# One user transpose per group, and the layer inputs rounded in three pieces

**Profile.** The page is one execution under the profiler, slowest core; times in us unless marked ns, Lnnn a source line. Parts: engine busy times, 40 slices in busy tenths (PEclk is TensorE's granted clock), DMA queues, the critical chain, the costliest instruction groups (busy, mean ns, idle before and its releaser), DMA issues.

```text
span 85.3 us, 1423 instructions
## 1 busy us (share of the span) xinstructions
PE 80.0 (94%) x451; PEld 66.3 (78%) x451; DVE 57.6 (68%) x151; ACT 52.5 (62%) x174; POOL 40.4 (47%) x57
## 2 busy tenths in 40 slices
PE   4999979999999999999999999999999999999920
PEld 1357668879889977997899878987898879878910
DVE  1714997996699999985558653985199423086751
ACT  1717658868886598972846464795479545980210
POOL 3476000577787787778778789930022040041200
PEclk9999999999999999999999999999999999999999
DMA  0999999999999999772200010000000000000000
GB/s 4 276 293 307 268 246 194 391 398 407 266 233 141 80 39 31 24 19 9 9 1 1 1 1 1 0 0 0 8 0 0 0 4 0 4 0 0 0 0 8
DMA packets 5353, 7.81 MB, mean 92 GB/s; under 512 B 1633, under 2 KB 2145, under 8 KB 5346
## 3 DMA queue, kind: packets, MB, share of 16 engines
q1 hardware_dynamic: 4320, 7.18, 24.9%
q0 software_dynamic: 1024, 0.54, 19.1%
q10 hardware_dynamic: 2, 0.00, 0.0%
HBM read 7.71 MB, written 0.02 MB: 91 GB/s over the span
## 4 chain that ended last, share of the span: by engine, by line
PE 94%; DVE 2%; ACT 1%; issue 1%; ACTq 0%; DVEq 0%
PE ps_l L836 14%; PE ps_l L838 14%; PE ps_l L839 14%; PE ps_l L883 6%; PE ps_h L791 4%; PE ps_h L792 4%; PE ps_h L798 4%; PE ps_h L799 4%; PE ps_h L802 4%; PE ps_xa L770 2%; PE ps_l L852 2%; PE ps_l L862 2%; PE ps_l L856 2%; PE ps_xa L783 2%; PE ps_xa L763 2%; PE ps_fm L823 2%
## 5 line engine op out<-in xcount | busy, mean ns | idle before, releaser
L301 POOL DMA_INDIRECT user_rows<-user_emb,emb_idx x16 | 15.6, 975 | 13.8 <-DMA w_raw<-w 7.5
L836 PE MATMUL ps_l<-w_hi,h_hi 128*128 128x512 f32 x52 | 21.2, 407 | 0.0
L838 PE MATMUL ps_l<-w_lo,h_hi 128*128 128x512 f32 x52 | 20.5, 395 | 0.0
L839 PE MATMUL ps_l<-w_hi,h_lo 128*128 128x512 f32 x52 | 20.5, 394 | 0.0
L313 POOL DMA_INDIRECT fm_rows<-fm_user,fm_idx x16 | 15.2, 950 | 4.9 <-issue 4.9
L597 DVE SCALAR_TENSOR_TENSOR dot_sink<-ps_l,w_diff 128x512 f32<-128x512 f32 x13 | 8.9, 689 | 12.0 <-PE ps_l L839 12.0
L839 PEld LDWEIGHTS ps_l<-w_hi,h_lo 128*128 128x128 f32 x52 | 9.8, 188 | 2.4
L836 PEld LDWEIGHTS ps_l<-w_hi,h_hi 128*128 128x128 f32 x52 | 9.8, 188 | 1.9 <-issue 0.2
L321 POOL TENSOR_TENSOR fm_rest<-fm_small,user_rows 128x128 f32<-128x128 f32 x8 | 4.0, 496 | 15.1 <-ACT face_scaled L378 10.6
L838 PEld LDWEIGHTS ps_l<-w_lo,h_hi 128*128 128x128 f32 x52 | 9.8, 188 | 1.7
L417 ACT ACTIVATE ps_l<-out_b 128x512 f32<-128x512 f32 x15 | 9.0, 601 | 3.3 <-DVE dot_sink L597 3.3
(11 more groups left out here) (146 smaller groups left out, 169.7 us busy)
## 6 DMA issues: line engine op xcount, KB each, us to landing
vis_in<-visual SPq DMA_DIRECT2D x8, 256.0 KB, 8.1
lookup_in<-lookup_inputs SPq DMA_DIRECT2D x8, 256.0 KB, 9.2
w_raw<-w SPq DMA_DIRECT2D x4, 256.0 KB, 7.3
out_b<-out_rows SPq DMA_DIRECT2D x1, 768.0 KB, 8.0
fold_w_sb<-fold_w SPq DMA_DIRECT2D x1, 512.0 KB, 3.6
user_rows<-user_emb,emb_idx POOLq DMA_INDIRECT x16, 8.7
w_raw<-hidden_w SPq DMA_DIRECT2D x1, 256.0 KB, 4.9
fm_rows<-fm_user,fm_idx POOLq DMA_INDIRECT x16, 3.7
```

Source lines behind the costliest of these rows:

```text
L301: nc.gpsimd.indirect_dma_start(out=user_rows[:, t, :], out_offset=None, in_=user_emb, in_offset=bass.IndirectOffsetOnAxis(ap=emb_idx[:, t: ...
L836: nc.tensor.matmul(o, hi, r(w2_hi[:, k, :]), start=(k == 0 and tile < ADDED_TILES), stop=False, skip_group_check=True)
L838: nc.tensor.matmul(o, hi, r(w2_lo[:, k, :]), start=False, stop=False, skip_group_check=True)
L839: last = nc.tensor.matmul(o, r(h_lo[:, parity, k, tc]), r(w2_hi[:, k, :]), start=False, stop=(k == KT - 1), skip_group_check=True)
```

**Timings so far.**

| | before |
|---|---|
| median of 3 runs | 88.13 us (86.99 to 88.85) |
| the profiled execution | 87.08 us, its span 85.3 us |
| TensorE matmul (PE) busy | 80.0 us, 94% of the span |
| VectorE (DVE) busy | 57.6 us, 68% |
| ScalarE (ACT) busy | 52.5 us, 62% |
| GpSimd (POOL) busy | 40.4 us, 47% |
| DVE busy, 20 to 30 us / 30 to 40 us / 40 to 50 us | 8.85 / 9.00 / 6.11 us |
| chain that ended last | PE 94%, DVE 2%, ACT 1% |

**Computes.**

```python
embeddings = concatenate([user, hour, face], axis=1)      # 5 x 64
vis = visual @ visu_w.T + visu_b                          # 256 -> 64
x = concatenate([embeddings, vis], axis=1)                # 384
x = relu(x @ w1.T + b1)                                   # 512
x = relu(x @ w2.T + b2)                                   # 512
x = x @ w3.T + b3                                         # 2
return softmax(fm + x, axis=1)
```

**Patch.** The user rows of both tiles of a group are transposed by one matmul of 128 columns instead of two of 64. Its result has the users of the first tile in partitions 0 to 63 and those of the second in 64 to 127, over 128 columns. The visual sum is written to SBUF (vis_sum). The inputs are rounded in three pieces: the visual part as soon as it is summed, then the users of either tile, read from their half of the partitions. The remainder is taken in the same three pieces. The transpose waits for the visual sum instead of the copy of its half, the one for group 2 goes behind the second block of layer 2 instead of the first, and for group 1 the copy and the sum of the projection stand one place earlier in the queues of ScalarE and VectorE.

```diff
-        def inputs_of(g):
+        def users_of(g):
 
-            return xa_bank(g)[:, GROUP:2 * GROUP]
+            return xa_bank(g)[:, GROUP:GROUP + P]
+
+        def user_part(x, parity, t):
+
+            return x[0:EMB, parity, t * P:(t + 1) * P]
...
             def inputs_hi(g, parity):
+                act.wait_ge(vis_summed, g + 1)
+                nc.scalar.activation(r(xa_hi[EMB:P, parity, :]), vis_sum[EMB:P, :], ACT.Identity,
+                                     bias=visb[EMB:P, :]).then_inc(xa_vis_hi_done, 1)
                 act.wait_ge(xa_ready, g + 1)
-                act.wait_ge(vis_summed, g + 1)
-                nc.scalar.activation(r(xa_hi[:, parity, :]), inputs_of(g), ACT.Identity,
-                                     bias=visb).then_inc(xa_hi_done, 1)
+                for t in range(TILES_PER_GROUP):
+                    last = nc.scalar.activation(r(user_part(xa_hi, parity, t)), users_of(g)[t * EMB:(t + 1) * EMB, :],
+                                                ACT.Copy)
+                last.then_inc(xa_hi_done, 1)
...
             w2_split(2)
+            projection_rest(1)
             w2_split(3)
-            projection_rest(1)
...
                 dve.wait_ge(vis_rest_done, g + 1)
-                nc.vector.tensor_tensor(out=inputs_of(g)[EMB:P, :], in0=xa_bank(g)[EMB:P, 0:GROUP],
+                nc.vector.tensor_tensor(out=vis_sum[EMB:P, :], in0=xa_bank(g)[EMB:P, 0:GROUP],
                                         in1=vis_rest[EMB:P, :], op=ALU.add).then_inc(vis_summed, 1)
 
             def inputs_lo(g, parity):
+                dve.wait_ge(xa_vis_hi_done, g + 1)
+                nc.vector.scalar_tensor_tensor(out=r(xa_lo[EMB:P, parity, :]), in0=vis_sum[EMB:P, :],
+                                               scalar=visb[EMB:P, :], in1=xa_hi[EMB:P, parity, :], op0=ALU.add,
+                                               op1=ALU.subtract)
                 dve.wait_ge(xa_hi_done, g + 1)
-                nc.vector.scalar_tensor_tensor(out=r(xa_lo[:, parity, :]), in0=inputs_of(g), scalar=visb,
-                                               in1=xa_hi[:, parity, :], op0=ALU.add,
-                                               op1=ALU.subtract).then_inc(xa_lo_done, 1)
+                for t in range(TILES_PER_GROUP):
+                    last = nc.vector.tensor_tensor(r(user_part(xa_lo, parity, t)),
+                                                   users_of(g)[t * EMB:(t + 1) * EMB, :],
+                                                   user_part(xa_hi, parity, t), ALU.subtract)
+                last.then_inc(xa_lo_done, 1)
...
             w2_rest(2)
+            sum_projection(1)
             w2_rest(3)
-            sum_projection(1)
...
                 pe.wait_ge(user_in[g], 16 * TILES_PER_GROUP)
-                pe.wait_ge(vis_rest_done, g + 1)
-                for t in range(TILES_PER_GROUP):
-                    last = nc.tensor.matmul(inputs_of(g)[0:EMB, t * P:(t + 1) * P],
-                                            user_rows[:, g * TILES_PER_GROUP + t, :], ident[:],
-                                            start=True, stop=True, is_transpose=True)
-                last.then_inc(xa_ready, 1)
+                pe.wait_ge(vis_summed, g + 1)
+                nc.tensor.matmul(users_of(g), user_rows[:, tiles(g), :].rearrange("p t d -> p (t d)"), ident[:],
+                                 start=True, stop=True, is_transpose=True).then_inc(xa_ready, 1)
...
-                    if k == 0 and users is not None:
+                    if k == 1 and users is not None:
                         transpose_users(users)
```

More of the change, by code:

```diff
@@ L110, in rec_program @@
         vis_rest = sb("vis_rest", [P, GROUP])
+        vis_sum = sb("vis_sum", [P, GROUP])
         xa_hi = sb("xa_hi", [P, 2, GROUP])
@@ L200, in rec_program @@
         xa_ready = sem("xa_ready")
+        xa_vis_hi_done = sem("xa_vis_hi_done")
         xa_hi_done = sem("xa_hi_done")
```

**Forecast.** TensorE was taken to bound the kernel; layer 1 of group 3 starting 0.65 us later, less 0.45 us from the transposes of groups 4 to 7, summed to +0.2 us: 88.3 us, range 87.1 to 89.4.

**Outcome.** Change in run time: +1.6%.

The changed kernel takes 89.25 us (median of 6 runs, 88.31 to 90.18) against 87.56 us for the kernel before on the same chips (6 runs). The ratio is 1.0164, 95% interval 1.0118 to 1.021, or 1.44 us more (1.03 to 1.84). The ratio leaves out slow runs, those over 1.5% above the fastest of the same kernel; the medians do not. The profiled execution took 88.86 us.

The account below looks back on a forecast made before the run.

Parts of the forecast that it names:

- slower end: Whole kernel: full-duration pieces, the first group waiting and no gain from the wide transpose together give 89.5 us.
- TensorE bounds the kernel: Whole kernel: TensorE is busy 94% of the span and makes up 94% of the chain of waits.
- one transpose saved is worth 0.11 us: Each of eight groups on TensorE: two transposes cost 0.23 us, one saved about 0.11; eight would give 0.9 us.
- forecast were 0.45: After layer 1 of group 3 starts: transposes of groups 4 to 7 give back 4 x 0.11 = 0.45 us.
- where most of the loss comes: Layer 1 of group 3 on TensorE: starts 0.65 us later, behind the remainders of groups 2 and 3 on VectorE.
- three pieces take 0.82 us where one took 0.40, 0.42 us more in each group: Remainder on VectorE: one piece of 256 columns and two of 128, priced by start-to-start times, add 0.42 us per group.
- only 0.19 us of the 0.84 is slack: VectorE's queue end at 34.59 us to layer 1 of group 3 at 34.78: 0.19 us absorbs part of 0.84 added.
- the first group: First group, counted only toward 89.5 us: it waits for its small remainder pieces too, 0.3 us more.
- one wide transpose costs as much as two narrow ones: Transposes on TensorE, counted only toward 89.5 us: the single wide transpose saves nothing over the pair.

**Why the prediction was right on the mechanism and short on its size.**

88.3 us were forecast, +0.2 us, with a range of 87.1 to 89.4 and a chance of 0.84 for a change within 2%. Measured are 89.25 us and a ratio of 1.0164, +1.44 us: inside the range and within 2% (the interval reaches 2.1%), but about seven times the forecast sum. That 89.25 us lies in the range is in part luck: the range reached up almost to a slower end (89.5 us) on which the forecast did not count, and the kernel before has a median of 87.56 us over six runs, where the forecast had started from 88.13.

**Main cause.** The remainder xa_lo, taken in three VectorE instructions instead of one, lengthens a queue in which VectorE has no idle time, and TensorE waits at its end for layer 1 of group 3. With the remainder in one instruction again, and all else as changed, the loss was gone (ratio to the kernel before 1.002); the split alone, put into the kernel before, cost 1.3 us, and in groups 2 and 3 alone 1.6 us (intervals 0.60 to 2.01 and 0.95 to 2.28).

**Right: TensorE bounds the kernel, and one transpose saved is worth 0.11 us.** The pair had cost 0.23 us; with one, the stretch from its start to the second matmul behind it fell from 0.46 to 0.35 us. After layer 1 of group 3 the changed kernel was 0.35 us shorter than before; forecast were 0.45.

**Right: where most of the loss comes.** The forecast put it at layer 1 of group 3, behind the remainders of groups 2 and 3, and said that what the earlier groups save is lost there. The trace shows one chain on VectorE from 23.41 to 36.79 us, ending at that layer, and 1.48 us of the loss arise between layer 1 of group 1 and it.

**Wrong in size: "three pieces take 0.82 us where one took 0.40, 0.42 us more in each group".** They took 1.07 us, 0.67 more. The forecast used the start-to-start times of instructions on all 128 partitions, which overlap with the one ahead of them: 0.48 us long, the next starts after 0.39 (0.39 and twice 0.21 are 0.81; 0.82 is a slip of rounding). The pieces, each starting on another half of the partitions than what ran ahead, did not: the 64 x 256 piece took 0.56 us until the next began, the first 64 x 128 piece 0.30 (0.28 long). Half the partitions saved nothing either, as a piece of 64 x 256 lasts 0.48 us like the whole of 128 x 256. The Trainium skill's "VectorE: DVE Perf Modes", section "Two Vector instructions with no wait between them", has a model for the missing overlap: an instruction is held until every earlier one has finished when its inputs or output start in another 32-partition quadrant than the last ones in that memory did. The traces agree: small pieces that both read partitions 0 to 63 took 0.48 us together, and 0.59 us where the second read partitions 64 to 127. The forecast's slower end had the price nearly right, each piece at its whole duration, 1.06 us.

**Wrong: "only 0.19 us of the 0.84 is slack".** In the changed kernel TensorE starts 0.14 us after the remainder ends, with nothing else to wait for. That hand-over was inside the 0.19, so the free part was 0.05 us. With both corrections the queue gives 2 x 0.67 - 0.05 = 1.29 us instead of 0.65; the trace has 1.48 us between layer 1 of group 1 and layer 1 of group 3. The remainder of group 3 accounts for 0.07 us of the rest. Before, it started at 34.12 us together with the readout of the dot product ahead; in the changed kernel it starts 0.11 us after that readout:

```profile
35.58 0.08 DVE L613 DVE_READ_ACCUMULATOR dot_sink<-ps_l,w_diff 128x1 f32 x1
35.69 0.48 DVE L577 SCALAR_TENSOR_TENSOR xa_lo<-vis_sum,visw_in,xa_hi 64x256 fp32r<-64x256 f32 x1
```

From the readout to its end pass 36.79 - 35.58 = 1.21 us, before 0.47: 0.74 us more. Another 0.11 us come ahead of the queue, whose first instruction starts 3.31 us after layer 1 of group 1 instead of 3.20.

**Missing from the sum: the first group.** It has no earlier work behind it to hide three pieces; the forecast had this only in its slower end, as 0.3 us. From the first transpose to layer 1 of group 1 the changed kernel took 0.52 us more, with a wait of 0.23 us for the first xa_lo on the way. With the remainder whole the excess was gone (-0.07), with the split confined to groups 2 and 3 too (+0.02). These are single profiles.

Together 0.52 + 1.48 - 0.35 = 1.65 us in the two profiles, beside the 1.44 us (1.03 to 1.84) of the runs. Two of the three terms of the forecast's slower end were the right ones; the third, that one wide transpose costs as much as two narrow ones, did not come.

**Left open.** With the remainder whole the changed kernel only drew level: 0.48 us until layer 1 of group 3 ate the transposes' gain. In its trace layer 1 of group 2 starts 0.29 us late, behind a remainder that waited 0.49 us for ScalarE's last piece, and the transpose of group 3 starts 0.18 us late, behind the visual sum; no run took the two apart. TensorE waits for the remainder ahead of the first matmul of layer 1, though only the fifth reads it, 0.56 us later in the changed kernel (36.92 to 37.48 us); moving the wait there was not tried. Nor was the wait for the sum taken away: the transpose now writes the partitions that VectorE is reading in the same PSUM bank. The Trainium skill's "PSUM — Partial Sum Buffer", section "PSUM bank collisions raise a hardware error", says that two engines may not be on one bank and quadrant at once; no run here shows it.

**What to carry to other kernels.**

A saving on the bounding engine is paid out only from the last point at which another engine holds it up; find that point, and count first what the change adds to the queue that ends there. A split lengthens a queue even where the numbers stay the same: here half the partitions took as long as all of them, so three pieces took 1.07 us for 0.40, and two groups so split cost as much as eight, within the noise of the runs. Price an instruction by rows of its own partition range and neighbours, and take the hand-over to the next engine out of what looks like slack.

**What the hardware showed unexpectedly.**

VectorE instructions on all 128 partitions often start while the one ahead is finishing (0.40 us apart at 0.48 us long; but 0.52 us apart where the second read what the first wrote). In the remainder a change to another half of the partitions took that overlap away: the pieces started 0.01 to 0.03 us after the end of the one before. Two 64 x 128 pieces took 0.48 us when both read the lower half and 0.59 us when the second read the upper.

One fp32 transpose of 128 x 128 delays the matmuls behind it by 0.12 us (0.35 - 0.23), about half of two of 128 x 64 (0.23), so the wider weights cost nothing where the matmuls follow without a wait.
